# Placement of side work in the embedding pipeline, of a spare tile and a table load at the hand-over, and of the experts' row preparation

## What was changed

- The comparison of the atom indices with the table (`same`), and the products that count it, move from j = 6, 7 and 8 to four quarters at j = 1 to 4 (DVE) and 2 to 5 (PE). The other small products move to j = 5 to 9.
- The four POOL copies of the class token move from j = 4 to one each at j = 4 to 7.
- At j = 2 the patch product goes ahead of the tile's turn. The early maxima start half a step earlier, and of the four turns of sequence 1 two move ahead by one step.
- The spare tile is written by a DMA of SP before the padding, and no longer by one of POOL after the last scatter. A one-column gelu ahead of the padding loads the table.
- The experts' rows are loaded in one DMA and not in two. They are normalized two tiles ahead (192 columns and not 256), rounded to f16 by ACT, and POOL makes the rest. PE turns three f16 pieces by products with an f16 identity, where it turned two f32 pieces. DVE then only copies the rest part; the subtractions behind the turn are gone.

```diff
-SMALLS = (2, 3, 4, 8, 9)
+SMALLS = (5, 6, 7, 8, 9)
-        EARLY_TURNS = {(NWIN + 1, 0): ((0, 0),), (NWIN + 1, 1): ((0, 1),), (NWIN + 2, 0): ((0, 2),),
-                       (NWIN + 2, 1): ((0, 3),), (NWIN + 3, 1): tuple((1, n) for n in range(HJ))}
+        EARLY_TURNS = {(NWIN, 1): ((0, 0),), (NWIN + 1, 0): ((0, 1),), (NWIN + 1, 1): ((0, 2),), (NWIN + 2, 0): ((0, 3),),
+                       (NWIN + 2, 1): ((1, 0), (1, 1)), (NWIN + 3, 1): ((1, 2), (1, 3))}
...
             attend_steps(sp, step)
+            sp.wait_ge(pool_setup, 1)
+            sp.dma_start(routed[E * CAP:E * CAP + P, :], padrow[:]).then_inc(pads_out[2], 16)
             pad_tiles(sp, 0)
...
-                    sp.dma_start(R[t.slot(RS)][:, 0:D + 1], routed[bass.ds(row, P), 0:D + 1]).then_inc(r_in[t.slot(RS)], 16)
-                    sp.dma_start(R[t.slot(RS)][:, D + 1:], routed[bass.ds(row, P), P + 1:ROW]).then_inc(r_in[t.slot(RS)], 16)
+                    sp.dma_start(R[t.slot(RS)][:], routed[bass.ds(row, P), :]).then_inc(r_in[t.slot(RS)], 16)
...
-                    for h in range(2):
+                if 4 <= j < 8:
+                    h, which = divmod(j - 4, 2)
+                    if which == 0:
                         pool.tensor_copy(ptm[h][:, :, :, NPATCH], spread(tabmv[:, :, NAT].unsqueeze(1), 1, IH))
+                    else:
                         pool.tensor_copy(pts[h][:, :, :, NPATCH],
...
             attend_steps(pool, step)
-            pool.dma_start(routed[E * CAP:E * CAP + P, :], padrow[:]).then_inc(pads_out[2], 16)
+            def rest_of_rows(n):
+                s = n.slot(2)
+                e_round.wait(pool, n)
+                pool.tensor_tensor(xs[s][:, D:2 * P], xe[s][:, P:D], xs[s][:, P:D], ALU.subtract)
+                pool.tensor_tensor(xs[s][:, 2 * P:], xe[s][:, 0:P], xs[s][:, 0:P], ALU.subtract).then_inc(e_rest.sem, 1)
             def estep(t, h, y):
+                if t.plus(1).exists(NT):
+                    rest_of_rows(t.plus(2))
                 if y.exists(NT):
...
             attend_steps(act, step)
+            act.activation(gelu_table[:], con[:, 0:1], ACT.Gelu)
             pad_tiles(act, 1)
+            def round_rows(n):
+                e_norm.wait(act, n)
+                e_T.wait(act, n.plus(-2))
+                act.activation(xs[n.slot(2)][:, 0:D], xe[n.slot(2)][:], ACT.Copy).then_inc(e_round.sem, 1)
...
-                if j in (6, 7):
-                    dve.wait_ge(patch_cut, G)
-                    same_atoms(dve, 2 * j - 12)
-                    same_atoms(dve, 2 * j - 11)
+                if 1 <= j < 5:
+                    dve.wait_ge(counted_quarter, j - 1)
+                    same_atoms(dve, j - 1)
...
             def estep(t, h, y):          # DVE
                 if t.exists(NT):
-                    e_hi.wait(dve, t)
+                    e_T.wait(dve, t)
                     e_h.wait(dve, t.plus(-2))
-                    dve.tensor_tensor(xel[t.slot(2)][:], bank[0][:, 0:P], xeh[t.slot(2)][:, 0, :], ALU.subtract)
-                    dve.tensor_tensor(xeh[t.slot(2)][64:P, 1, :], bank[0][64:P, P:2 * P], xeh[t.slot(2)][64:P, 1, :],
-                                      ALU.subtract).then_inc(e_lo.sem, 1)
-                if t.plus(1).exists(NT):
-                    normalize(t.plus(1))
+                    dve.tensor_copy(xel[t.slot(2)][:], bank[1][:, 0:P]).then_inc(e_lo.sem, 1)
...
+                            if t.plus(1).exists(NT):
+                                normalize(t.plus(2))
                             e_hh2.wait(dve, h)
...
+            def count_quarter(c):        # PE, after tile_project, at j = 2 to 5
+                if c == 0:
+                    pe.wait_ge(small_read, 3)
+                    pe.wait_ge(ones_ready, 1)
+                    pe.wait_ge(route_w_in, 48)
+                pe.wait_ge(same_ready, c + 1)
+                for n in range(B // 4):
+                    o = 64 + c * B // 4 + n
+                    last = pe.matmul(bank[3][0:NAT, o:o + 1], same[:, n, :], ones[:, 0:1], start=True, stop=True)
+                last.then_inc(counted_quarter, 1)
...
             def estep(t, h, y):          # PE
                 if t.exists(NT):
-                    e_norm.wait(pe, t)
+                    e_rest.wait(pe, t)
+                    e_hi.wait(pe, t.plus(-1))
                     e_lo.wait(pe, t.plus(-1))
-                    for k in range(2):
-                        last = pe.transpose(bank[0][:, k * P:(k + 1) * P], xe[t.slot(2)][:, k * P:(k + 1) * P], ident)
+                    for k in range(3):
+                        last = pe.matmul(bank[k // 2][:, k % 2 * P:(k % 2 + 1) * P], xs[t.slot(2)][:, k * P:(k + 1) * P], ident_h[:],
+                                         start=True, stop=True)
```

More of the change, by code:

```diff
@@ L58 @@
 VW = H * 32 + DE
-R_X, R_RSTD, R_PROB, R_ID = 1, 257, 258, 259
+R_X, R_RSTD, R_PROB, R_ID = 1, 193, 194, 195
 RS = 6
@@ L76 @@
 IT = 2
-SMALLS = (2, 3, 4, 8, 9)
+SMALLS = (5, 6, 7, 8, 9)
 EARLY = 2
-GAP = 100
 K_ID, K_TRI, K_KLO, K_K2M, K_K2A, K_VALID, K_IDS, K_BASE, K_FIRST, K_TILE, K_PART, K_PADID, K_HALF = (
@@ L207, in build @@
         sel = sb("sel", [P, P], F16)
+        ident_h = sb("ident_h", [P, P], F16)
         padrow = sb("padrow", [P, ROW])
+        gelu_table = sb("gelu_table", [P, 1])
         tabst = sb("tabst", [P, HG, 2, NAT + 1], F16)
@@ L258, in build @@
         attend_ctx.close()
-        R = [sb(f"r{i}", [P, ROW + D - P]) for i in range(RS)]
-        xe = [sb(f"xe{i}", [P, 2 * P]) for i in range(2)]
+        R = [sb(f"r{i}", [P, ROW]) for i in range(RS)]
+        xe = [sb(f"xe{i}", [P, D]) for i in range(2)]
+        xs = [sb(f"xs{i}", [P, 3 * P], F16) for i in range(2)]
         xeh = [sb(f"xeh{i}", [P, 2, P], F16) for i in range(2)]
@@ L274, in build @@
         IH = B // 2
-        with nc.sbuf_tensor("same", [P, B, NAT], BF16) as same:
-            pass
         xi = [sbe(f"xi{i}", [PR, C, PATCH * IMG]) for i in range(2)]
@@ L323, in build @@
         vt = [sbe(f"vt{i}", [PR, VW]) for i in range(G)]
-        gap = sbe("gap", [P, GAP])
+        same = sbe("same", [P, B // 4, NAT], BF16)
         ptm = [sbe("ptm0", [P, IH, 3 * HG, NR], F16)]
@@ L380, in build @@
         ones_ready = sem("ones_ready")
+        counted_quarter = sem("counted_quarter")
         values_zeroed = sem("values_zeroed")
@@ L443, in build @@
         r_in = [sem(f"r_in{i}") for i in range(RS)]
-        e_norm, e_T, e_hi, e_lo = ev("e_norm"), ev("e_T"), ev("e_hi"), ev("e_lo")
+        e_norm, e_round, e_rest, e_T, e_hi, e_lo = (ev("e_norm"), ev("e_round"), ev("e_rest"), ev("e_T"), ev("e_hi"),
+                                                    ev("e_lo"))
         e_h = ev("e_h", 2)
@@ L530, in same_atoms @@
             q = slice(c * B // 4, (c + 1) * B // 4)
-            dve.tensor_tensor(same[:, q, :], spread(con[:, K_IOTA:K_IOTA + NAT].unsqueeze(1), 1, B // 4),
+            dve.tensor_tensor(same[:], spread(con[:, K_IOTA:K_IOTA + NAT].unsqueeze(1), 1, B // 4),
                               spread(txtT[:, q].unsqueeze(2), 2, NAT), ALU.is_equal).then_inc(same_ready, 1)
-        EARLY_TURNS = {(NWIN + 1, 0): ((0, 0),), (NWIN + 1, 1): ((0, 1),), (NWIN + 2, 0): ((0, 2),),
-                       (NWIN + 2, 1): ((0, 3),), (NWIN + 3, 1): tuple((1, n) for n in range(HJ))}
+        EARLY_TURNS = {(NWIN, 1): ((0, 0),), (NWIN + 1, 0): ((0, 1),), (NWIN + 1, 1): ((0, 2),), (NWIN + 2, 0): ((0, 3),),
+                       (NWIN + 2, 1): ((1, 0), (1, 1)), (NWIN + 3, 1): ((1, 2), (1, 3))}
         def tile_x(t):
@@ L654, in _ @@
             sp.wait_ge(counted, 1)
-            sp.wait_ge(small_read, 7)
+            sp.wait_ge(small_read, 5)
             sp.dma_start(maskd.rearrange("i a b n -> i (a b n)"), mask[:]).then_inc(mask_out, 16)
@@ L678, in _ @@
             attend_steps(sp, step)
+            sp.wait_ge(pool_setup, 1)
+            sp.dma_start(routed[E * CAP:E * CAP + P, :], padrow[:]).then_inc(pads_out[2], 16)
             pad_tiles(sp, 0)
             def estep(t, h, y):
-                if t.exists(NT):
+                if t.exists(NT + 1):
                     if t.r is None and t.c == 0:
@@ L688, in estep @@
                         sp.wait_ge(tiles, 1)
-                    if t.plus(-RS).exists(NT):
+                    if t.plus(-RS).exists(NT + 1):
                         sp.wait_ge(e_out[t.slot(RS)], t.plus(-RS).of(RS) * 16 + 16)
                     row = sp.value_load(tl[0:1, bass.ds(t.lin(1), 1)] if t.r is not None
-                                        else tl[0:1, t.c:t.c + 1], min_val=0, max_val=E * CAP)
-                    sp.dma_start(R[t.slot(RS)][:, 0:D + 1], routed[bass.ds(row, P), 0:D + 1]).then_inc(r_in[t.slot(RS)], 16)
-                    sp.dma_start(R[t.slot(RS)][:, D + 1:], routed[bass.ds(row, P), P + 1:ROW]).then_inc(r_in[t.slot(RS)], 16)
+                                        else tl[0:1, min(t.c, NT - 1):min(t.c, NT - 1) + 1], min_val=0, max_val=E * CAP)
```

(85 more changed lines are left out.)

## What the kernel has to compute

```python
h = tok_ref(x, ...)                                   # LN, (36 patches x 768) @ W_lin, LN, cls, pos
h = concatenate([h, txt_ref(x_txt, ...)], axis=1)     # atom table rows
h = h + attn_ref(layernorm(h), w_qkv, w_out)          # 12 heads, softmax(q k^T) k, then w_out
xt = layernorm(h).reshape(-1, 192)
probs = softmax(xt @ Ws + bs); routes = argmax(probs); prob_max = max(probs)
y_e = gelu(xt @ W1[e] + b1[e]) @ W2[e] + b2[e]        # 192 -> 768 -> 192, e = routes
h = h + y_e * prob_max
```

## Baseline

| | before |
|---|---|
| time, median of 3 | 616.71 us (614.64 to 617.74) |
| profiled execution, time and span | 612.72 us and 610.9 us |
| PE busy | 514.9 us (84%) |
| DVE busy | 464.6 us (76%) |
| ACT busy | 415.8 us (68%) |
| POOL busy | 336.4 us (55%) |
| PE busy, 460 to 520 us (experts) | 60.00 of 60.00 us |
| PE, DVE, ACT, POOL busy, 20 to 40 us | 15.97, 15.49, 9.48, 13.96 us |
| granted clock, 100 to 120 us | 0.50 |
| granted clock, 400 to 430 us | 0.50 |

### Its profile

The page is one execution under the profiler, slowest core; times in us unless marked ns, Lnnn a source line. Parts: engine busy times, 40 slices in busy tenths (PEclk is TensorE's granted clock), DMA queues, the critical chain, the costliest instruction groups (busy, mean ns, idle before and its releaser), DMA issues.

```text
span 610.9 us, 26528 instructions
## 1 busy us (share of the span) xinstructions
PE 514.9 (84%) x9552; PEld 454.2 (74%) x9553; DVE 464.6 (76%) x1401; ACT 415.8 (68%) x1090; POOL 336.4 (55%) x494
## 2 busy tenths in 40 slices
PE   5598998578998988899888989730999999999994
PEld 4598896457777767677776767520999999999993
DVE  4776967458898888899898988654677878788782
ACT  4455653359788888698888989520677777777772
POOL 2669765024788878688878788871122322323222
PEclk9988997579999999899999999955799999999998
DMA  8624123233334433333334433003122222222210
GB/s 205 167 48 79 30 35 81 59 74 76 77 75 94 95 91 68 86 89 83 83 86 94 94 91 81 19 25 97 34 71 71 60 71 56 69 67 58 65 50 2
DMA packets 96409, 45.17 MB, mean 74 GB/s; under 512 B 70012, under 2 KB 90790, under 8 KB 96314
## 3 DMA queue, kind: packets, MB, share of 16 engines
q1 hardware_dynamic: 87444, 35.02, 25.7%
q0 software_dynamic: 8032, 8.38, 4.6%
q10 hardware_dynamic: 838, 0.48, 0.3%
HBM read 28.02 MB, written 12.66 MB: 67 GB/s over the span
## 4 chain that ended last, share of the span: by engine, by line
PE 59%; POOL 12%; issue 9%; DVE 9%; ACT 6%; DMA 2%; ACTq 1%; SPq 0%; POOLq 0%; DVEq 0%
PE bank L1885 11%; PE bank L1646 6%; PE bank L1771 5%; PE bank L1758 4%; PE bank L1761 3%; ACT pa L1017 3%; PE bank L1863 3%; PE bank L1864 3%; PE bank L1865 3%; PE bank L1868 3%; PE bank L1867 3%; PE bank L1558 2%; PE bank L1588 2%; PE bank L1654 2%; POOL otl L872 2%
## 5 line engine op out<-in xcount | busy, mean ns | idle before, releaser
L883 POOL DMA_INDIRECT out<-res,r x49 | 48.3, 985 | 140.0 <-DVE res L1502 136.6
L1017 ACT ACTIVATE pa<-bank,seen_now 119x468 f32<-119x468 f32 x128 | 83.2, 650 | 43.1 <-PE bank L1646 41.0
L1090 ACT ACTIVATE hf<-bank,b1T 128x128 f32<-128x128 f32 x294 | 81.4, 376 | 33.6 <-PE bank L1868 33.6
L1204 DVE TENSOR_REDUCE mxa<-bank 119x3 bf16<-119x468 f32 x128 | 81.4, 636 | 11.7 <-PE bank L1659 11.1
L1646 PE MATMUL bank<-moving,tabst 32*64 32x156 f16 (+1 forms) x768 | 69.8, 236 | 22.1 <-ACT pa L1017 10.4
L1646 PEld LDWEIGHTS bank<-moving,tabst 32*64 32x64 f16 (+1 forms) x768 | 43.1, 104 | 41.1 <-issue 28.8
L1885 PE MATMUL bank<-w_hi,hh 128*128 x294 | 72.3, 246 | 0.2 <-DVE hl L1495 0.2
L1495 DVE TENSOR_TENSOR hl<-hf,hh 128x384 f16<-128x384 f32 x98 | 54.6, 559 | 23.3 <-ACT hh L1095 21.4
L1885 PE MATMUL bank<-w_lo,hh 128*128 x294 | 72.3, 246 | 0.0
L1885 PE MATMUL bank<-w_hi,hl 128*128 x294 | 72.3, 246 | 0.0
L1646 PE MATMUL bank<-q,tabmv 32*55 32x156 f16 (+1 forms) x768 | 68.7, 232 | 0.0
(11 more groups left out here) (274 smaller groups left out, 2054.1 us busy)
## 6 DMA issues: line engine op xcount, KB each, us to landing
wstage<-in_L_ffn_W SPq DMA_DIRECT2D x32, 192.0 KB
r<-routed SPq DMA_DIRECT2D x49, 96.5 KB, 1.9
wstage<-in_L_ffn_W SPq DMA_DIRECT2D x16, 288.0 KB, 4.0
xi<-in_x SPq DMA_DIRECT2D x6, 576.0 KB, 11.6
moving<-ptm SPq DMA_DIRECT2D x32, 83.2 KB
vimg<-vt SPq DMA_DIRECT2D x12, 219.4 KB, 2.6
tok<-txtd SPq DMA_DIRECT2D x32, 59.5 KB
v<-vimg SPq DMA_DIRECT2D x64, 27.8 KB
```

Source lines behind the costliest of these rows:

```text
L1017: act.activation(pa[a.slot(2)][j][:], bank[4][0:NAT, 0:HG * SK], ACT.Exp, scale=float(D) ** -0.5 / QK_SCALE ** 2, bias=gone).then_inc(exp_ ...
L1090: last = act.activation(hf[s][:, fc, :], bank[2 + 2 * s + c][:, m * P:(m + 1) * P], ACT.Gelu, bias=b1T[:, bass.ds(ex * FC + fc, 1)], scale ...
L1204: dve.tensor_reduce(mxa[f.slot(2)][0:NAT, :, 32 * j + DH], bank[3 if f.c < EARLY else 7][0:NAT, 0:HG * SK].rearrange("p (g n) -> p g n", g ...
```

## Timing with the edit

New time over old: 1.0199, so slower.

The kernel became slower: 626.12 us (625.0 to 629.16, 4 runs) against 617.23 us for the kernel before beside it (614.64 to 619.25, 4 runs). The ratio is 1.0199, with a 95% interval of 1.0148 to 1.025. The profiled execution of the changed kernel took 626.52 us, with a span of 624.7 us.

What follows compares the result with a forecast made beforehand. It took PE's own work as the experts' limit and engine chains as the limit in embedding and hand-over. Gains of 2.7 + 2.0 + 6.0 = 10.7 us, taken as 9, gave 607.7 us, range 602 to 613.5 us.

Steps and rivals of the forecast that it cites:

- 2.7 us in the experts: Expert stage: three f16 turns take 0.165 us on PE instead of 0.22, saving 0.055 us a tile over 49 tiles.
- 2.0 us at the hand-over: Hand-over to the experts: 1.5 us from the spare tile written early, about 0.5 us from rows made ahead.
- 6.0 us in the embedding: Embedding: 3 us from comparisons and counts, 1 us from class-token copies, 2 us from two early turns leaving the tail.
- the experts' side work called off the path: Expert stage: ACT's added rounding, about 0.3 us a tile, still fits; what DVE loses is off the path.
- PE has no idle time here, so only PE's own work counts: Expert stage: PE taken as the only limit, the basis for the 2.7 us gain.
- The named way to a slower kernel: Experts: ACT late with gelu, PE waiting 0.2 us a step; with crowded embedding about 620 us; slower by over 0.5%: 0.06.
- POOL's spare tile: Hand-over: written early, it lets the last scatter and padding land at about 419.7 us instead of 421.2, 1.5 us.
- the price of ACT's padding: Hand-over: ACT's padding taken at 2.9 us, against 4.6 us for POOL's spare tile, which lands last.
- One load instead of two: Hand-over: rows made ahead were to bring about 0.5 us at the first tile.
- The comparisons and counts: Embedding: about 3.7 and 1.9 us on the chain; moved to j = 1 to 4, 3 us of 5.6 gained.
- The early maxima, priced at 2 us: Embedding's tail: two early turns, about 1.4 us each on the chain at the half clock, leave it, giving 2 us.

## Looking back

### Why the prediction was wrong

The prediction was 607.7 us, a gain of 9 us, from three sums: 2.7 us in the experts, 2.0 us at the hand-over, 6.0 us in the embedding, with the experts' side work called off the path. Measured were 626.12 us against 617.23 us, a ratio of 1.0199 (1.0148 to 1.025).

**The main cause: the distance of two tiles closes a circle through a ring of six row buffers.** The step that failed is "PE has no idle time here, so only PE's own work counts". PE's work is the limit only as long as its input is there; the prediction counted the work of each engine in a step, and did not ask when the rows of a tile prepared earlier can be loaded. The load of a tile waits until the scatter of the tile six before has landed. Scattered two steps after its turn, tile t-2 frees the buffer of tile t+4. When rows were normalized one tile ahead, three steps lay between the normalization that delays a scatter and the one that needs its buffer, 3 x 3.46 = 10.4 us; two tiles ahead there are two, 6.8 us. The way itself, with 2.1 to 3.6 us until the scatter has landed and about 2 us for the load, took 7.2 to 8.7 us in the changed kernel, mostly about 7.3 us. Between 460 and 600 us DVE's wait for loaded rows rose from 1.5 to 27.7 us, and the time from the first to the last second layer from 165.1 to 175.2 us. Two runs show the cause from both sides. With nothing but the distance, and with it the normalization's place on DVE, changed in the kernel before, the circle took 7.8 to 7.9 us in the stretch read, that time was 188.0 us and the kernel 4.1% slower. With the changed kernel's load freed once DVE has read the rows, the scatter's row numbers being copied first, it was 163.5 us, and the kernel was 0.65% faster than before (ratio 0.9935, 0.9902 to 0.9968); distance and place are those of the change there, and only the load's wait for the scatter's landing is gone.

The Trainium skill, in "DMA: Bandwidth & Descriptors", section "Anatomy of one DMA — SWDGE (gpsimd) path", puts the fixed part of a DMA at about 2.0 us, most of it for the confirmation that the data has landed. The traces are near it for the scatter, which POOL issues: 2.1 us at the least and 2.4 us in the median in the changed kernel. The loads of 98 KB, which SP issues, took 1.9 us in the median, a little less.

**The saving on PE was right in a step and too high in the sum.** A turn in f16 pieces should save 0.055 us a tile. A step that does not wait went from 3.46 to 3.41 us, and with the circle cut 163.5 us stand against 165.1 us: 1.6 us and not 2.7 us, since every sixth step, the first of a round of the loop, took about 0.1 us longer than before (3.65 to 3.81 against 3.55 to 3.60 us). This is a small gain beside the loss that its preparation brought.

**The named way to a slower kernel was another one.** It had ACT late with gelu by its added rounding, and PE waiting 0.2 us in each step. With the circle cut and the rounding kept, PE was busy 59.55 of 60 us: ACT fits.

**The hand-over was over-estimated.** 2.0 us were foreseen. From the padding's row numbers to the first second layer it took 22.6 us instead of 23.8 us. Without POOL's spare tile the last part of the wait for the padding fell from 4.36 to 3.73 us, by 0.6 us and not by 1.5 us. The step that failed is the price of ACT's padding: the 2.9 us taken for it are the median of four tiles, and the last of them was 4.4 us on its way and landed with the spare tile, at about 421.2 us. One load instead of two brought 0.5 us on SP, and the rounding and the subtractions gave part of it back.

**The embedding: what it gained was given back at one step.** 6.0 us were foreseen. The comparisons and counts did leave the chain. But at j = 2 the new order puts the patch product ahead of the table's turn on PE. ACT's square stands behind the table's rounding, which now waits for that turn, and DVE's rest of the table stands behind a scaling that needs the square, by way of POOL. PE idled 3.6 us, its projections then ran at a granted clock of 0.50, and the patch turn of j = 3 was 5.4 us later. At the last patch turn 0.8 us of that was left. The front half alone measured 1.0032 (0.9996 to 1.0067) of the kernel before; with the old order of this one step it measured 0.9923 (0.9884 to 0.9963), about 4.7 us faster, where 8.0 us had been foreseen for embedding and hand-over together. The prediction put no price on the new order of j = 2. The early maxima, priced at 2 us, gave nothing that shows: from the last patch turn to the first exp it took 29.3 us, before 29.4 us, and over all traces of this case it was 28.4 to 29.3 us with the maxima moved and 27.5 and 29.4 us without, so no gain can be told from the spread.

What stays open: the kernel with both mends, the freed load and the old order of j = 2, was not run. Nor was the normalization's new place on DVE with the old distance of one tile in the kernel before.

### What to carry to other kernels

When a preparation is moved further ahead, draw the circle that it closes: who frees the buffer, what that one waits for, and how many steps lie between; then compare the durations of that way, DMA landings included, with that number of steps. A buffer held until a DMA that reads only a few of its bytes has landed is held too long: copy those bytes and free it with the last compute read. When two operations change places on one engine, follow the order of all engines through that step, since a later neighbour may feed, by three engines, what the moved one waits for.

### What the runs showed of the hardware

A read that a full queue hides shows once the queue runs dry. The loop over the experts' tiles has rounds of six tiles, and at the first of each PE's sequencer reads the packed expert numbers (the tile `words`) into a register between the turn and the first layer. In the kernel before, between 460 and 600 us, the first product of the first layer started 0.29 to 0.36 us behind the start of the turn there, and 0.11 to 0.23 us elsewhere. In the changed kernel it started 1.27 to 1.32 us behind it at all six such places between 474 and 586 us, and 0.11 to 0.47 us elsewhere; the read stands in the gap, at 518.9 us and 0.31 us long behind the turn of 518.71 us. With the subtractions behind the scatter the same gap is the 0.93 us that the profile names "issue", at 505.26 us. A wait of PE alone does not make it: with the rows made one tile ahead PE waited about 1.3 us ahead of nearly every turn, and the first product came 0.42 to 0.59 us behind the turn's start, and 1.27 to 1.29 us only at the start of a round. How the gap divides between the read and the address computation behind it was not measured.

The same attention instructions took between 264.8 and 273.7 us in the profiled executions of this case, from the first to the last rounding of the output. In the longest, from one sequence's rounding to the next 7.1 to 9.9 us passed, but 10.7 to 12.9 us five times, and of its nine stretches of 30 us from 130 to 400 us six had a mean granted clock of 0.89 to 0.94 (two in the shortest, both 0.94) and the others 1.00. Whether the clock fell because the sequences stretched, or they stretched because it fell, no run tells.
